# Gate blocks of routed expert tiles: broadcast copies from one SBUF partition in place of a DRAM buffer

**Trace summary.** The page is one execution under the profiler, slowest core; times in us unless marked ns, Lnnn a source line. Parts: engine busy times, 40 slices in busy tenths (PEclk is TensorE's granted clock), DMA queues, the critical chain, the costliest instruction groups (busy, mean ns, idle before and its releaser), DMA issues.

```text
span 1352.7 us, 20722 instructions
## 1 busy us (share of the span) xinstructions
PE 1275.6 (94%) x7216; PEld 974.2 (72%) x7216; DVE 831.3 (61%) x2242; ACT 617.1 (46%) x1119; POOL 497.6 (37%) x480
## 2 busy tenths in 40 slices
PE   6999879999989989999999989999998999999997
PEld 4688746666668868787888866666665778878785
DVE  8856588888737845444544359888874754343322
ACT  3543236455544554444444414545545554444442
POOL 0243433333122324454434453244301544354443
PEclk9999989999999999999999989999999999999999
DMA  7200243434122013332222224111103322222232
GB/s 192 60 1 1 47 69 56 70 51 70 25 95 106 1 38 96 116 93 85 70 73 78 93 44 115 33 40 33 41 14 134 112 85 68 83 68 79 71 97 94
DMA packets 57303, 94.57 MB, mean 70 GB/s; under 512 B 13328, under 2 KB 18320, under 8 KB 57008
## 3 DMA queue, kind: packets, MB, share of 16 engines
q1 hardware_dynamic: 51504, 83.64, 22.1%
q0 software_dynamic: 5120, 9.12, 4.2%
q10 hardware_dynamic: 576, 0.50, 0.2%
HBM read 70.54 MB, written 2.36 MB: 54 GB/s over the span
## 4 chain that ended last, share of the span: by engine, by line
PE 81%; DVE 6%; issue 5%; ACT 4%; POOL 3%; DMA 1%; ACTq 0%; SPq 0%; POOLq 0%; DVEq 0%
PE PS L237 16%; PE PS L228 11%; PE PS L229 11%; PE PS L230 11%; PE PS L238 8%; PE PS L1769 5%; PE PS L1797 5%; PE PS L1747 5%; PE PS L482 3%; ACT PT L1561 2%; DVE PS L1632 1%; POOL HLM L1028 1%; PE PS L202 1%; PE PS L1781 1%; PE PS L1773 1%
## 5 line engine op out<-in xcount | busy, mean ns | idle before, releaser
L1028 POOL TENSOR_TENSOR HLM<-HFM,HHM 128x512 fp32r<-128x512 f32 x176 | 233.3, 1328 | 264.9 <-ACT HHM L989 150.8
L1105 DVE TENSOR_TENSOR HFM<-HR,GB 128x512 f32<-128x512 f32 x176 | 145.2, 831 | 295.7 <-POOL HLM L1028 270.1
L237 PE MATMUL PS<-W,HHM 128*128 128x512 f32 (+1 forms) x800 | 294.0, 402 | 5.9 <-POOL HLM L1028 5.2
L1561 ACT ACTIVATE PT<-PS 128x512 f32<-128x512 f32 (+1 forms) x352 | 177.4, 557 | 170.9 <-PE PS L1781 134.7
L1632 DVE CUSTOM_DVE_ANT_0 PS<-PS,MKB 128x128 f32<-128x128 f32 (+3 forms) x512 | 234.2, 523 | 22.8 <-PE PS L1747 22.6
L976 ACT ACTIVATE HR<-PS,B 128x512 f32<-128x512 f32 (+1 forms) x200 | 137.4, 687 | 218.2 <-PE PS L230 217.5
L238 PE MATMUL PS<-W,HLM 128*128 128x256 f32 (+1 forms) x800 | 223.9, 280 | 0.0
L237 PEld LDWEIGHTS PS<-W,HHM 128*128 128x128 f32 (+1 forms) x800 | 150.1, 188 | 51.4 <-POOL HLM L1028 15.4
L228 PE MATMUL PS<-XH,W 128*128 128x512 f32 (+1 forms) x400 | 158.5, 396 | 2.4 <-DVE W L619 2.2
L229 PE MATMUL PS<-XH,W 128*128 128x512 f32 (+1 forms) x400 | 158.2, 395 | 0.0
L230 PE MATMUL PS<-XL,W 128*128 128x512 f32 (+1 forms) x400 | 158.1, 395 | 0.0
(11 more groups left out here) (157 smaller groups left out, 2128.5 us busy)
## 6 DMA issues: line engine op xcount, KB each, us to landing
GB<-gates SPq DMA_DIRECT2D x64, 256.0 KB, 3.3
RAW<-in_m_w SPq DMA_DIRECT2D x50, 256.0 KB, 5.8
QZ<-QKH SPq DMA_DIRECT2D x124, 64.0 KB, 2.6
GB<-gates SPq DMA_DIRECT2D x32, 224.0 KB, 2.7
GB<-gates SPq DMA_DIRECT2D x32, 192.0 KB, 2.8
KS<-QKH POOLq DMA_DIRECT2D x80, 64.0 KB, 3.7
GB<-gates SPq DMA_DIRECT2D x32, 160.0 KB, 2.5
GB<-gates SPq DMA_DIRECT2D x32, 128.0 KB, 2.9
```

The source lines that it names most:

```text
L237: pe.matmul(PS[:, 4 + j, :].rearrange("p (a n) -> p a n", a=2), h_hi[:, tok], w, start=first, stop=False)
L1028: pool.tensor_tensor(HL[0:w, k % 2, :], h_tile(k), HH[0:w, k % 3, :].bitcast(F32), ALU.subtract).then_inc(ms["hl"], 1)
L1105: dve.tensor_tensor(HF[:, k % 2, :], HR[:, k % HRN, :], GB[:, n % NG, :], ALU.mult).then_inc(ms["h"], 1)
L1561: act.activation(PT[:, m % RING, 0:w], PS[:, st_bank(m), 0:w], ACT.Exp, scale=0.25).then_inc(A["exp"], 1)
```

**Timings so far.**

| | before |
|---|---|
| device time, median of 3 (lowest, highest) | 1354.38 us (1353.08, 1355.25) |
| the profiled execution: its time, its span | 1354.49 us, 1352.7 us |
| TensorE matmul busy | 1275.6 us, 94% |
| VectorE busy | 831.3 us, 61% |
| ScalarE busy | 617.1 us, 46% |
| GpSimd busy | 497.6 us, 37% |
| hardware DMA queue q1 | 83.64 MB, 22.1% of 16 engines |
| granted TensorE clock, mean | 0.982 |

**Reference program.**

```python
h = relu(einsum('td,ndf->ntf', flat, shared_w1) + shared_b1[:, None, :])
shared_out = einsum('ntf,nfd->td', h, shared_w2) + shared_b2.sum(0)
out = flat + shared_out
scores = sigmoid(flat @ centroids.T) + bias
vals, idx = top_k(scores, 4)
gating = zeros_like(scores).at[arange(T)[:, None], idx].set(vals)
gating = gating / clip(gating.sum(-1, keepdims=True), 1e-08)
def step(acc, ew):
    w1, b1, w2, b2, g = ew
    hj = relu(flat @ w1 + b1)
    yj = hj @ w2 + b2
    return (acc + yj * g[:, None], None)
rout, _ = scan(step, zeros_like(flat), (routed_w1, ..., gating.T))
y = out + rout
```

**Patch.** The DRAM buffer, the store into it and the wait for that store are gone. Each load of a block (or of the part of it that belongs to one expert) reads that expert's row of GF in SBUF, one partition, with a step of zero over the rows of the block. Destination, issuing queue, order, ring and all other waits are as they were.

```diff
-        gates_out = nc.dram_tensor("gates", (2, NR, SEQ), F32, kind="Internal").ap()
...
                         if r == 0:
                             sp.wait_ge(ms["gf"], s + 1)
-                            sp.dma_start(gates_out[s % 2], GF[GROW:GROW + NR, s % 2, :]).then_inc(ms["gd"], 16)
-                            sp.wait_ge(ms["gd"], 16 * (s + 1))
                         if r >= NG or s > 4 * occ:
                             sp.wait_ge(ms["h"], ONE + n - NG + 1)
                         for e_, p0, p1 in pieces(r):
                             sp.dma_start(GB[p0:p1, n % NG, :],
-                                         gates_out[s % 2, e_].partition_broadcast(p1 - p0)).then_inc(ms[f"gb{n % NG}"], 16)
+                                         GF[GROW + e_:GROW + e_ + 1, s % 2, :].unsqueeze(1).broadcast_to([1, p1 - p0, SEQ])).then_inc(ms[f"gb{n % NG}"], 16)
```

**Estimate beforehand.** The prediction took the expert phases to become bound by gate-block copies out of one SBUF partition: 1354 - 553 + 1740 = 2541 us, or 2917 at the slower pace. It predicted 2540 us, range 2400 to 2950.

**Effect.** The kernel now needs 76.6% more time.

| | before | after |
|---|---|---|
| device time, median | 1354.82 us (4 runs, 1353.08 to 1355.85) | 2393.31 us (4 runs, 2391.52 to 2394.29) |
| ratio | | 1.7663, 95% interval 1.7639 to 1.7686 |
| span of the profiled execution | 1352.7 us | 2392.2 us |
| TensorE matmul busy | 1275.6 us, 94% | 1540.6 us, 64% |
| first to last gate multiply, expert phase 1 | 504.2 to 786.0 us: 281.8 us | 509.1 to 1310.1 us: 801.0 us |

What follows compares the result with a forecast made beforehand.

Steps and rivals of the forecast that it cites:

- a ring of four blocks: Gate-block buffers in the expert phases: claimed unable to hide copies taking 9.9 us a block where a tile takes 3.2.
- The pace of one path: DMA reads of one SBUF partition: estimated at 26.5 GB/s, a little above 21.8, a sixteenth of the measured 349 GB/s.
- the sum: Whole-kernel time: 1354 us less 553 us of load issuing in the expert phases, plus 1740 us of copies, giving 2541 us.
- the way in which the phases were taken out and put back: Expert phases: 553 us, in which loads were issued before, was subtracted from 1354 us and 1740 us of copies added.
- an estimate of 2497 us: Whole-kernel time if the gate-block copies run at the skill's 27.2 GB/s for one port of eight partitions.
- one path for all gate rows: Gate-block loads in the expert phases: all 46.1 MB counted at one partition's pace, 26.5 GB/s, taking 1740 us.
- The sum's term for the copies: Gate-block loads of both expert phases: 46.1 MB at 26.5 GB/s take 1740 us, or 2116 us at 21.8.
- The small gain at the start: First tile of each expert phase: removing the store and wait wins at most 2.9 us of TensorE idle time.
- The strongest way to the other side: Gate-block loads: repeated reads of one partition go as fast as one DRAM row's, about 1351.5 us; faster given 0.13.

**Why the prediction missed its range though it named the mechanism.**

**The main cause of the outcome.** The copies are held by the path over which DMA reads the source's group of partitions in SBUF. A 256 KB block that is read from one group took 9.6 us, 27.3 GB/s, where the kernel before needs about 3.2 us from one gate multiply to the next, so the two expert phases took 1597 us from first to last multiply instead of 566. With the gate rows read four at a time from partitions 64 to 67 the kernel took 2652 us; with the same access from partitions 64, 68, 72 and 76 it took 1355 us, beside 1354 us before the change. With only the placement of the experts changed, so that neighbours lie in different groups, it took 2136 us instead of 2393 us. The Trainium skill, page "SBUF — State Buffer", section "Door 1: The DMA port swizzle", has partitions 64 to 67 on one port, 68 to 71 on another, and 27.2 GB/s for a port; the 9.6 us for 256 KB and the groups of four agree with it. That section also puts partitions 96 to 99 on the port of 64 to 67; no run here reads from there.

**Where the kernel was bound, and the direction.** The prediction said that TensorE bound the routed tiles and that a ring of four blocks can't hide a source slower than the tiles. Both hold: before the change TensorE was busy in 159.1 of the 160 us from 540 to 700 us, and after it the gate multiplies follow the copies. Nearly all of the loss lies in the two expert phases, 519 and 512 us of 1040.

**The pace of one path was set a little too low.** The prediction divided the 349 GB/s that the start of the kernel moved into 128 partitions by sixteen paths, 21.8 GB/s, and raised that to 26.5. No row stood behind the sixteen paths or behind the raise, so it is partly luck that the figure came out near the measured one. It means 9.9 us for a block; measured were 9.6 us with the change in place and mostly 9.8 us with every piece read from one group of four partitions. This last kernel is the case that the sum describes, and it took 2475 us, not 2541. Its phases took 1678 us from first to last multiply where the sum had 1740, and all else 795 us where the sum had 801. So the pace, and the way in which the phases were taken out and put back, account for about 66 us of the miss of 148 us (2541 - 2393). The prediction also gave an estimate of 2497 us by the 27.2 GB/s that the Trainium skill states for a port (page "SBUF — State Buffer", section "Door 1: The DMA port swizzle"); that was closer for that case.

**The step that failed: one path for all gate rows.** The sum's term for the copies, 1740 us, let every byte pass over one path, one after the other; the phases measured 1597 us. The sixteen gate rows lie in partitions 64 to 79, which are four groups, and the queue holds more than one block in flight (19.7 us from issue to landing, two blocks of 9.6 us). Near the tiles where expert 4, 8 or 12 begins, and where expert 15 is followed by expert 0, two groups can be read at a time, and gaps of 6 to 8 us stand between those of 9.6. With the partitions folded into one group the short gap at the change from expert 7 to 8 was gone and the time rose from 2393 to 2475 us: these overlaps are worth 81.5 us. The range began at 2400 us because nothing in the sum allowed for them; the time lay 7 us below it.

**The small gain at the start.** The prediction gave the removed store and wait at most 2.9 us of TensorE. With the change in place it can't be seen: the first block lands so late that the first multiply starts at 509.1 us instead of 504.2. With each block read from all sixteen gate rows, which takes the path out of the way, the first multiply starts at 502.1 us and TensorE's 2.0 us wait shrinks to 0.3 us, yet the kernel took 1356.8 us against 1354.8 us (ratio 1.0018, 1.0008 to 1.0028). So nothing was gained. Loads land later than from DRAM (4.5 us against 2.9 in the median), a gate multiply waits for its block, VectorE makes the low part of the next batch's input behind it, and TensorE waits 2.65 us for that at 528 us, which it did not do before. A wait for weights also grew from 1.3 to 2.4 us in the second phase. What makes up the rest is open.

**The strongest way to the other side.** It said that a repeated read of one partition might go as fast as that of one DRAM row. The 9.6 us for a block against 2.9 us to land from DRAM answers it.

**What to carry to other kernels.**

Before a DMA source is moved from DRAM to SBUF, divide the bytes by what the source partitions can give (here about 27 GB/s for a group of four), not by the width of the destination: a block of 256 KB repeated out of one partition took 9.6 us, from four partitions of one group 10.7 us, and from four partitions in four groups 2.6 us. Compare that with the pace of the consumer, here 3.2 us for a tile, since a ring of buffers only hides latency. And look where the source rows lie: the order of sixteen rows in sixteen partitions alone was worth 257 us here.

**What the runs showed of the hardware that was not expected.**

- Four rows from one group of partitions came out slower (10.7 us for a block, 24.5 GB/s) than one row from it (9.6 us, 27.3 GB/s). With four rows the DMA share was 0.23 instead of 0.88. The Trainium skill, page "DMA: Bandwidth & Descriptors", section "Why a DMA increments its semaphore by 16 and not by 1", has a DMA use the largest number of engines up to 16 that divides the slowest dimension of both sides, here four; the share near a quarter agrees. Why the block took longer is open.
- That quarter of the engines is not slow: with four rows in four groups (DMA share 0.26 from 500 to 510 us) it brought a block in 2.6 us, about 101 GB/s, and the kernel kept its time (1355.5 us).
- A DMA engine's busy share says little about bytes. The loads' queue stood at 65.8% of 16 engines after the change with 83.38 MB moved, and at 22.1% before it with 83.64 MB.
- The push back reaches the issuing queue: one issue on SyncE took 5974 ns in the median and up to 9752 ns, against 338 ns in the median before. Push back is not all of it: with sixteen rows in four groups, where the copies no longer set the pace, an issue still took 597 ns in the median.
- TensorE's mean granted clock fell from 0.982 to 0.784 while it waited for blocks, and the matmuls of the down product (128x512 and a second shape in one mean) took 557 ns instead of 402. Since the copies set the pace, no price of its own can be read from that here.
